# Softmax arrays in ringA with carries put in by masked operations, and the last nine bulk units filled with bo by ScalarE, with x added by the load

## The diff under test

- **Softmax arrays**: ex, xs, fwd and bwd lie in ringA; the wait for the bulk stores of ringC goes. The flags lie denser in ringB, the masks that hold 0 or -1e30 are bf16.
- **Carries**: two scans beside the pairs (groups 2 and 3) mark, per row, the columns that a carry from the row before (from_start) or the row behind (to_end) reaches; group 4 makes the additive forms of the masks. In the softmax the forward and backward results are combined right after the first scans, and each of the two carries is then put in by one scalar_tensor_tensor (mask with carry, then with the result). The second scans with carries go.
- **The end of the softmax**: reciprocal and product go in two parts, 512 and 384 columns; TensorE transposes the first part as soon as it is there, ScalarE copies its scores, VectorE those of the second.
- **The last nine bulk units** (35 to 43): ScalarE fills the buffer with bo, POOL issues a load that adds x to it (accum_op), SP stores. They use all four buffers in turn. VectorE's nine adds go, as do SP's loads of these units; POOL, which had nothing to issue between its last fetch and its first scatter, issues ten loads there. SP has the nine stores at other places.

The diff, cut to its core:

```diff
-        f_cont, f_next = (ringB[0:GH, k * GE:k * GE + GE // 2].bitcast(bf16) for k in range(2))
-        neg_cont, neg_next = (ringB[0:GH, k * GE:(k + 1) * GE] for k in range(2, 4))
-        xs, fwd, bwd, total = (ringC[0:GH, k * GE:(k + 1) * GE] for k in range(4))
-        ex = ringA[0:GH, 0:GE]
+        f_cont, from_start, f_next, to_end, neg_cont, neg_next, neg_start, neg_end = (
+            ringB[0:GH, k * GE // 2:(k + 1) * GE // 2].bitcast(bf16) for k in range(8))
+        ex, xs, fwd, bwd = (ringA[0:GH, k * GE:(k + 1) * GE] for k in range(4))
...
+        HAD = [EARLY // 2 + (MIDDLE - EARLY) // 3] * 2 + [(MIDDLE - EARLY) // 3, 0]
+
...
-            k = u - MIDDLE
-            n = (MIDDLE - EARLY) // 3
-            return (0, 1, 3)[k % 3], k // 3 + (EARLY // 2 + n if k % 3 < 2 else 0)
+            i, k = (0, 3, 1, 2)[(u - MIDDLE) % 4], (u - MIDDLE) // 4
+            return i, k + HAD[i]
...
             def bulk_store(u):
                 i, n = bulk_at(u)
-                sp.wait_ge(bulk_add[i], n + (1 if u < BULK else 2))
+                if u < MIDDLE:
+                    sp.wait_ge(bulk_add[i], n + 1)
+                else:
+                    sp.wait_ge(bulk_sum[i], 16 * (n - HAD[i] + (1 if u < BULK else 2)))
                 for piece, rows_out in bulk_pieces(u, ob, out):
                     sp.dma_start(rows_out, piece).then_inc(bulk_st[i], 16)
...
-            for u in range(EARLY, MIDDLE + CALM):
-                if u < MIDDLE and (u - EARLY) % 3 < 2:
+            for u in range(EARLY, MIDDLE):
+                if (u - EARLY) % 3 < 2:
                     a = 2 + (u - EARLY) // 3 * 2 + (u - EARLY) % 3
                     if a < G:
-                if u > EARLY:
-                    if u + 2 == MIDDLE + 2:
-                        sp.wait_ge(lag3, T)
+                if EARLY < u < MIDDLE - 2:
                     bulk_load(u + 2)
                 bulk_store(u)
+            for u in range(MIDDLE, MIDDLE + 4):
+                bulk_store(u)
 
             def attend(g, h, b, on):
-                u = MIDDLE + CALM + g
-                if 0 <= g and u + 2 <= BULK:
-                    bulk_load(u + 2)
-                if 0 <= g and u <= BULK:
+                for u in ((), (MIDDLE + 6, MIDDLE + 7), (MIDDLE + 8,))[g] if 0 < g < 3 else ():
                     bulk_store(u)
...
+                if g == 0:
+                    for u in range(MIDDLE + 4, MIDDLE + 6):
+                        bulk_store(u)
...
+            for u in range(MIDDLE, BULK + 1):
+                pool.wait_ge(bulk_bo, u - MIDDLE + 1)
+                for piece, rows_in in bulk_pieces(u, xb, x):
+                    pool.dma_start(piece, rows_in, accum_op=ALU.add,
+                                   max_dma_last_dim=BR * D * 2).then_inc(bulk_sum[bulk_at(u)[0]], 16)
             for i in range(4):
                 pool.wait_ge(bulk_st[i], 16 * BULK_STORES[i])
...
+            def fill(u):
+
+                i, n = bulk_at(u)
+                need(act, bulk_st[i], 16 * n)
+                k = BR if u < BULK else REST + 1
+                nc.scalar.copy(bulk[i][:, 0:k * D].rearrange("p (r d) -> p r d", d=D),
+                               bob[:, None, :].to_broadcast([P, k, D])).then_inc(bulk_bo, 1)
+
+            fill(MIDDLE)
+            act.wait_ge(lag3, T)
+            for u in range(MIDDLE + 1, MIDDLE + 4):
+                fill(u)
             act.wait_ge(act_sm, 1)
             nc.scalar.activation(ex, xs, ACT.Exp).then_inc(act_sm, 1)
 
-            act.wait_ge(s_al, 1)
+            for u in range(MIDDLE + 4, MIDDLE + 6):
+                fill(u)
+            act.wait_ge(al_ps, 5)
+            nc.scalar.copy(sc_all[:, 0:4, :, :], bank[4][:, 0:4 * GH].rearrange("p (j g n) -> p j g n", j=4, n=H)).then_inc(s_al, 1)
+            act.wait_ge(s_al, 2)
             for t in range(1, T, 2):
+                if t in (3, 5, 9):
+                    fill(MIDDLE + {3: 6, 5: 7, 9: 8}[t])
                 need(act, ag4, t - 2 * J + 1)
...
+                    nc.vector.tensor_tensor_scan(from_start, f_cont, f_cont, 1.0, ALU.mult, ALU.min).then_inc(s_reach, 1)
+                if g == 3:
+                    nc.vector.tensor_tensor_scan(to_end[:, ::-1], f_next[:, ::-1], f_next[:, ::-1], 1.0,
+                                                 ALU.mult, ALU.min).then_inc(s_reach, 1)
+                if g == 4:
+                    dve.wait_ge(s_reach, 2)
+                    nc.vector.tensor_scalar(neg_start, from_start, -1.0, BIG, ALU.add, ALU.mult)
+                    nc.vector.tensor_scalar(neg_end, to_end, -1.0, BIG, ALU.add, ALU.mult)
...
-            dve.wait_ge(bulk_st[2], 16 * BULK_STORES[2])
             dve.wait_ge(x_ps, 2)
...
                 flags = (neg_cont, neg_next) if is_max else (f_cont, f_next)
+                reach = (neg_start, neg_end) if is_max else (from_start, to_end)
                 o0, o1, init = (ALU.add, ALU.max, -BIG) if is_max else (ALU.mult, ALU.add, 0.0)
 
-                def scans(first_f, first_b):
-                    nc.vector.tensor_tensor_scan(fwd, flags[0], values, first_f, o0, o1)
-                    sm.link(nc.vector.tensor_tensor_scan(bwd[:, ::-1], flags[1][:, ::-1], values[:, ::-1], first_b, o0, o1))
-                scans(init, init)
+                nc.vector.tensor_tensor_scan(fwd, flags[0], values, init, o0, o1)
+                sm.link(nc.vector.tensor_tensor_scan(bwd[:, ::-1], flags[1][:, ::-1], values[:, ::-1], init, o0, o1))
 
                 nc.vector.tensor_copy(col[:, 0:1], fwd[:, GE - 1:GE])
                 nc.vector.tensor_copy(col[:, 1:2], bwd[:, 0:1]).then_inc(pe_sm, 1)
                 passes[0] += 1
-                add_unit(MIDDLE + 2 * passes[0] - 2)
+                dve.wait_ge(pe_sm, 2 * passes[0] - 1)
+                if not is_max:
+                    sm.link(nc.vector.tensor_tensor(bwd, bwd, ex, ALU.subtract))
+                sm.link(nc.vector.tensor_tensor(fwd, fwd, bwd, ALU.max if is_max else ALU.add))
                 dve.wait_ge(al_ps, 2 * passes[0] - 1)
...
-                add_unit(MIDDLE + 2 * passes[0] - 1)
                 dve.wait_ge(al_ps, 2 * passes[0])
                 sm.link(nc.vector.tensor_copy(carry[:, :], bank[3][0:GH, 0:2]))
-                scans(carry[:, 0:1], carry[:, 1:2])
+                for i in range(2):
+                    sm.link(nc.vector.scalar_tensor_tensor(fwd, reach[i], carry[:, i:i + 1], fwd, o0, o1))
 
             both_scans(xs, True)
-            sm.link(nc.vector.tensor_tensor(total, fwd, bwd, ALU.max))
-            nc.vector.tensor_tensor(xs, xs, total, ALU.subtract).then_inc(act_sm, 1)
+            nc.vector.tensor_tensor(xs, xs, fwd, ALU.subtract).then_inc(act_sm, 1)
             dve.wait_ge(act_sm, 2)
             both_scans(ex, False)
 
-            sm.link(nc.vector.tensor_tensor(bwd, bwd, ex, ALU.subtract))
-            sm.link(nc.vector.tensor_tensor(total, fwd, bwd, ALU.add))
-            sm.link(nc.vector.reciprocal(total, total))
-            sm.link(nc.vector.tensor_tensor(xs, ex, total, ALU.mult))
-            nc.vector.engine_nop().then_inc(pe_sm, 1)
-            dve.wait_ge(al_ps, 2 * passes[0] + 1)
+            for lo, hi in ((0, 4 * P), (4 * P, GE)):
+                sm.link(nc.vector.reciprocal(fwd[:, lo:hi], fwd[:, lo:hi]))
+                nc.vector.tensor_tensor(xs[:, lo:hi], ex[:, lo:hi], fwd[:, lo:hi], ALU.mult).then_inc(pe_sm, 1)
+            dve.wait_ge(al_ps, 2 * passes[0] + 2)
             nc.vector.memset(aT[1], 0.0)
-            nc.vector.tensor_copy(sc_all[:, 0:4, :, :], bank[4][:, 0:4 * GH].rearrange("p (j g n) -> p j g n", j=4, n=H))
-            sm.link(nc.vector.tensor_copy(sc_all[:, 4:J, :, :], bank[5][:, 0:3 * GH].rearrange("p (j g n) -> p j g n", j=3, n=H)))
-            nc.vector.engine_nop().then_inc(s_al, 1)
-
+            nc.vector.tensor_copy(sc_all[:, 4:J, :, :], bank[5][:, 0:3 * GH].rearrange("p (j g n) -> p j g n", j=3, n=H)).then_inc(s_al, 1)
+            dve.wait_ge(s_al, 2)
...
                     weigh(j)
-                    if j == 3 and 0 <= g and MIDDLE + CALM + g <= BULK:
-                        add_unit(MIDDLE + CALM + g)
...
-            pe.wait_ge(pe_sm, 5)
             for j in range(J):
+                if j in (0, 4):
+                    pe.wait_ge(pe_sm, 5 + j // 4)
                 ins = nc.tensor.transpose(bank[4 + j // 4][:, (j % 4) * GH:(j % 4 + 1) * GH],
                                           xs[:, j * P:(j + 1) * P], ident[0:GH, 0:GH])
-            ins.then_inc(al_ps, 1)
+                if j in (3, J - 1):
+                    ins.then_inc(al_ps, 1)
```

More of the change, by code:

```diff
@@ L27 @@
 MIDDLE = EARLY + 3 * G // 2
-CALM = 4
 PARTS = ((0, 4), (4, J))
@@ L195, in gnn_program @@
         st_q = sem2("q_stored_part")
+        bulk_bo, bulk_sum = sem("bulk_filled_with_bo"), [sem(f"bulk_x_added_by_load_{i}") for i in range(4)]
         bulk_ld, bulk_st, bulk_add = ([sem(f"bulk_{n}_{i}") for i in range(4)] for n in ("loaded", "stored", "added"))
@@ L203, in gnn_program @@
```

(2 more changed lines are left out.)

## What the kernel has to compute

```python
h = jnp.maximum(_layernorm(x), 0.0)
x = x + relu(segment_sum(edge_weight[:, None] * (h @ W)[src], dst))       # layer 0
h = jnp.maximum(_layernorm(x), 0.0)
Q, K, V = h @ Wq, h @ Wk, h @ Wv                                          # 8 heads of 32
score = einsum('ehd,ehd->eh', Q[dst], K[src]) / sqrt(32)
score = score + relu(edge_attr @ W1 + b1) @ W2 + b2
ex = exp(score - segment_max(score, dst)[dst])
alpha = ex / segment_sum(ex, dst)[dst]
x = x + segment_sum(alpha[:, :, None] * V[src], dst) @ Wo + bo            # layer 1
```

## Where the time went without the edit

| | |
|---|---|
| three runs | 919.46, 919.27, 913.96; median 919.27 us |
| the profiled execution | 915.22 us, of that its span 912.9 |
| busy share of the span | PE 76%, DVE 65%, POOL 54%, ACT 50% |
| DMA | 223.98 MB, 245 GB/s in the mean |
| POOL, output scatters | 98, of 990 ns in the mean |
| VectorE, L954, attention scans | 196, of 465 ns in the mean |

### Profiler output for the unedited kernel

One profiled execution on the slowest core, in us unless ns is written; L12 is line 12 of the kernel. 1 busy time (PEld: TensorE's weight loads), 2 busy tenths in 40 slices (PEclk: granted clock), 3 DMA queues, 4 the chain that ended last, 5 costly groups with the idle time before them and its releaser, 6 DMA issues.

```text
span 912.9 us, 13153 instructions
## 1 busy us (share of the span) xinstructions
PE 693.2 (76%) x3704; PEld 538.8 (59%) x3704; DVE 594.0 (65%) x1678; ACT 455.4 (50%) x1375; POOL 491.4 (54%) x422
## 2 busy tenths in 40 slices
PE   1458888879999999649999999999113777788840
PEld 0235666656666776438888888887012555566630
DVE  5469888887888765006755565565497768788730
ACT  1437878778888886314444444444003644555300
POOL 6888888887888620076656565520000000777774
PEclk9978999999999999969999999999555789999985
DMA  7778999998999975473788788888575554555621
GB/s 236 236 253 284 314 336 341 335 322 285 342 337 340 299 251 186 184 207 112 270 303 288 268 310 282 287 297 259 220 243 186 197 173 132 188 184 187 195 96 51
DMA packets 121913, 223.98 MB, mean 245 GB/s; under 512 B 27462, under 2 KB 100801, under 8 KB 110835
## 3 DMA queue, kind: packets, MB, share of 16 engines
q1 hardware_dynamic: 76994, 158.65, 52.3%
q0 software_dynamic: 18864, 38.81, 12.5%
q10 hardware_dynamic: 25984, 25.69, 8.1%
HBM read 133.05 MB, written 102.76 MB: 258 GB/s over the span
## 4 chain that ended last, share of the span: by engine, by line
PE 45%; DMA 20%; DVE 17%; issue 5%; ACT 5%; POOL 4%; ACTq 1%; SPq 1%; DVEq 0%; POOLq 0%
PE bank L972 39%; DMA out_x<-bulk 6%; DMA q<-ringC 5%; DVE small L954 4%; DMA out_x<-ringC 3%; DMA flags<-cont 3%; POOL out_x L498 2%; ACT ringB L601 2%; PE bank L1087 2%; DVE store L943 1%; PE bank L1068 1%; DVE bulk L288 1%; PE bank L1041 1%; DVE pz L739 1%; PE bank L1145 1%
## 5 line engine op out<-in xcount | busy, mean ns | idle before, releaser
L498 POOL DMA_INDIRECT out_x<-store,out_scatter x98 | 97.0, 990 | 203.4 <-DVE store L943 178.3
L453 POOL DMA_INDIRECT store<-h,slot_gather x98 | 134.2, 1370 | 116.8 <-PE bank L1087 64.9
L972 PE MATMUL bank<-Wkv_sb,small 128*128 128x256 f32 x784 | 187.2, 382 | 0.5 <-ACT small L623 0.5
L972 PEld LDWEIGHTS bank<-Wkv_sb,small 128*128 128x128 f32 x784 | 150.6, 192 | 21.4 <-ACT small L623 0.8
L972 PE MATMUL bank<-Wo_sb,small 128*128 128x256 f32 x392 | 114.1, 417 | 36.5 <-DVE store L943 36.5
L638 ACT ACTIVATE ringA<-store,scores 128x32 f32<-128x32 f32 x392 | 87.5, 308 | 97.2 <-PE bank L1145 69.6
L842 DVE TENSOR_TENSOR work<-bank,msgs 128x256 f32<-128x256 f32 x98 | 41.2, 421 | 134.5 <-PE bank L972 134.5
L453 POOL DMA_INDIRECT ringC<-in_x,dst_gather x98 | 92.6, 945 | 44.7 <-issue 25.4
L972 PE MATMUL bank<-Wq_sb,small 128*128 128x256 f32 x392 | 104.4, 390 | 9.1 <-ACT ringC L529 8.9
L954 DVE TENSOR_TENSOR_SCAN small<-flags,small,bank 128x128 f32<-128x128 bf16 x196 | 83.0, 465 | 40.3 <-PE bank L1145 34.6
L972 PE MATMUL bank<-W_sb,small 128*128 128x256 f32 x392 | 105.9, 395 | 0.0
(11 more groups left out here) (177 smaller groups left out, 1246.5 us busy)
## 6 DMA issues: line engine op xcount, KB each, us to landing
bulk<-in_x SPq DMA_DIRECT2D x34, 1152.0 KB, 7.0
out_x<-bulk SPq DMA_DIRECT2D x34, 1152.0 KB, 9.3
ringA<-q SPq DMA_DIRECT2D x14, 896.0 KB, 6.8
ringB<-x SPq DMA_DIRECT2D x14, 896.0 KB, 5.4
ringC<-in_x SPq DMA_DIRECT2D x7, 1152.0 KB, 8.3
out_x<-ringC SPq DMA_DIRECT2D x7, 1152.0 KB, 9.4
x<-ringB SPq DMA_DIRECT2D x14, 512.0 KB, 3.9
h<-ringB ACTq DMA_DIRECT2D x14, 512.0 KB, 9.3
```

The source lines that it names most:

```text
L453: pool.indirect_dma_start(to, None, table, bass.IndirectOffsetOnAxis(ap=at, axis=0), **more).then_inc(landed, 16)
L498: pool.indirect_dma_start(out, bass.IndirectOffsetOnAxis(ap=out_i[:, t:t + 1], axis=0), store[:, t * D:(t + 1) * D], None, bounds_check=N ...
L972: return nc.tensor.matmul(o, lhsT, rhs, start=start, stop=stop)
```

## Timing with the edit

The edit saved 4.5% of the run time.

| | before | after |
|---|---|---|
| median of the runs | 916.62 us (4 runs) | 872.63 us (871.12 to 874.82) |
| ratio | | 0.9554, interval 0.9499 to 0.9608 |
| profiled execution, span | 915.22, 912.9 | 874.82, 872.9 |
| TensorE's transposes of the scores, start | 639.62 | 641.38 |
| scores ready | 699.39 | 678.99 |

The forecast of 878 (range 852 to 906, faster) holds. The forty microseconds between the two spans lie in two places: VectorE's last add is 18.9 earlier (879.09 to 860.18), and the tail behind it is 21.1 shorter (33.8 to 12.7), because POOL has no backlog of scatters left. The rows of POOL after, as in the earlier trace rows: the first load that adds x, the first scatter, the last but two, which waits for VectorE's add, and the last, 1.6 us behind the end of the last add.

A forecast was written before the change was run, and what follows sets the result against it. Bound: POOL's scatter backlog at the end, starting when the last bulk store lands. Forecast: flags at 723.7, 83 tiles 131.1, low clock 6.2, last add 3.0, tail 11.84, and 2.3 give 878 us; range 852 to 906.

The forecast's parts named there:

- The wait for ringC: Ahead of the softmax: with its arrays in ringA the copies start at 640.65 instead of 651.76, -11.1 us.
- The pair loop: Pair groups 2 to 4: one more scan in group 2 is paid in full, +2.0 us (bounds 0 and 4).
- The softmax: Softmax up to the scores: -5.0 and -5.6 us in two passes, -1.4 at its end; scores ready at 678.3.
- The fills: ScalarE's fills for units 35 to 43: 2.2 us each, POOL's loads starting at 643.0.
- p: Time each of units 35 to 43 takes in the DMA engines: 9.2 us, between 6.6 and 11.3.
- The step that failed: which transfer is late: Attention's start: flags of group 2 land at 723.7, 17 us behind tile 14's 706.3; group 0's x1 rows hidden.
- signs of being right: Attention's start: SP waits for the store of unit 42 until about 717; flags release tile 14's scan.
- the clock term: After the flags pause TensorE restarts at the low clock: eight tiles at 2.35 in place of 1.58, 6.2 us.
- The sum: Whole time from tile 14 on: 723.7 + 131.1 + 6.2 + 3.0 + 11.84 + 2.3 = 878.
- The end: Output scatters: POOL's start at 724 and reach 851, ahead of the last add (864), no longer the bound.
- the slow add: Adding loads: DMA waits for each destination row before writing, nothing overlaps, p = 16, time 932; chance 0.12.
- The cheap add: Adding loads: the load hides its second read, p up to 7.5, time 855 to 865; chance 0.25 (below 868).

The follow-up runs named there:

- e3: The changed kernel with the masked operations undone, the softmax carries put in by second scans again; 871.83 us.
- e1: The changed kernel with POOL's loads of the last nine units as plain loads that do not add; 854.2 us.
- e6: The changed kernel with the adding loads cut into pieces of 2304 bytes in place of 4608; 870.71 us.
- e8: The changed kernel with only units 35 to 38 summed by adding loads, 39 to 43 by SP's plain load and VectorE's add; 866.5 us.
- e2: The changed kernel with the adding loads from unit 39 on held until the x1 rows of group 0 have landed; 878.64 us.
- e5: The changed kernel with bo of the last nine units added by POOL's own instruction, plain loads by SP, no fills; 887.33 us.

## Afterwards

### Why the prediction was right, step by step

**The wait for ringC** went as said: the first copy follows TensorE's transposes at once.

**The pair loop.** TensorE's idle time in group 2 went from 0.47 to 1.70, and from the group loop's first product of the q rows (400.71 before, 401.38 after) to that place it is 1.1 us longer. I had paid the scan in full with 2.0; half was still covered.

**The softmax.** From the transposes to the scores 37.6 us, where the working has 678.3 - 641.6 = 36.7. Masked operations 1.17 (said 1.13), the last part with the two reciprocals 8.8 (said 8.5). With the edge stage 0.7 later by drift, the scores are at 678.99 against 678.3. But e3 shows that 6.0 us of this gain, though real, move nothing: the waits behind it take them back.

**The fills** take 2.12 (said 2.2), the loads begin at 643.1 (said 643.0).

**p.** The first four sums land 8.5 us apart. The eighth, that of unit 42, was there when its store went out at 704.80, so over eight units p was (704.8 - 643.1)/8 = 7.7; taken was 9.2, between the bounds 6.6 and 11.3, and the term 8p was 12 us too large. An adding load alone moves 1.26 MB in 7 us of 89.2%, about 202 GB/s, 5.8 us for a unit; its store must lie in the rest. The Trainium skill, "Collectives: The Full Stack", section "Why ReduceScatter is half of AllGather", gave the prediction an estimate of 4.8 and 7.1 with the store; its direction (a second read at the cost of the rate) agrees with e1, where the landing falls from 17.3 to 9.1 without the add, but the measured unit is longer (7.7), and the time by it, 861, is too low. That a second read is what makes the add slow, no run here shows.

**The step that failed: which transfer is late.** The prediction has the x1 rows of group 0 landed at 688, 4 us behind tile 0's need, and the flags of group 2 holding tile 14 for 17 us. In after the x1 rows landed at 705, and the store of unit 42 went out at 704.80 (said 716.6), so SP did not wait for it until 717. The flags, asked for at 713.21, were there before tile 14 came, and no flags released its scan: both of these signs of being right failed. What I had wrong is the landing of a load of 1 KB rows beside adding loads: I gave it the time of an undisturbed one, and it has to take turns, packet for packet, with packets that hold an engine six times as long (0.335 against 0.059 us). e6 shows that the length of those packets counts, e8 that without them the same rows land in 8.5 us. Once x1 holds attention for 20 us, the flags are in time; once x1 is given way (e2), the flags wait of 10.5 us comes out.

That the forecast came so close is in good part luck. With the measured p its own sum gives 804.5 + 8 x 7.7 = 866, with flags landed at 704.8 + 0.4 + 6.7 = 711.9. The wait for x1, which it did not have, brought tile 14 at 725.11, 13.2 us behind that, and so within 1.4 of the 723.7 of the forecast; the clock term below, which did not come, took 6.2 off. What the forecast had right is that the adding loads would hold back what SP loads for attention's start: tile 14 by 17 us in its sum, by 725.11 - 706.3 = 18.8 measured.

**The clock.** I put 6.2 us for eight tiles at the low clock behind tile 14. The stretches of after (length, busy us of the engines, granted clock, DMA share, GB/s):

```profile
684.00:705.00 21.00, 2.33 (x7) 1.38 (x6) 0.85 (x2) 6.04 (x20) 1.56 (x2) 0.58 1.05 242
705.00:709.00 4.00, 3.22 (x9) 2.60 (x10) 2.27 (x7) 0.00 (x0) 0.00 (x0) 0.50 1.09 429
709.00:713.00 4.00, 3.44 (x15) 2.54 (x15) 2.83 (x9) 2.54 (x9) 1.19 (x2) 0.79 0.99 414
713.00:717.00 4.00, 3.41 (x21) 2.64 (x20) 3.07 (x9) 4.00 (x20) 0.58 (x1) 1.00 1.03 408
```

TensorE was busy for 2.33 of the 21 us of the pause; the clock stands at 0.50 (1.2 GHz) behind it and is full (2.4 GHz) from 713 on. The eleven tiles from 3 to 14 took 725.11 - 705.55 = 19.6 us, 2.2 more than at 1.58: a third of the term, and ahead of tile 14, not behind it. The term was mis-sized because the tiles of before from which I took it went under two low spells, one behind the softmax and one behind an add of VectorE: granted 0.50, 0.71, 0.50 and 0.73 from 699 to 703, 711, 715 and 719.

**The sum.** Tile 14 at 725.11 for 723.7 (+1.4, p and x1 together), no ramp behind it (-6.2), 83 tiles in 132.1 for 131.1 (+1.0), last add 3.0 as said, the tail 12.7 for 11.84 (+0.9), around the span 1.9 for 2.3 (-0.4): 878 - 3.3 = 874.8, the profiled execution.

**The end.** Attention and not POOL is the bound after, as said: the first scatter at 727.41 (said 724), and the scatters at the end wait for VectorE's adds (859.22). The rivals: the slow add needed p above 15.5. The cheap add (855 to 865) needed p up to 7.5, and 7.7 is hardly above it; what speaks against it is not p but that the add does cost: 202 GB/s for the adding load, and the 18 us of e1.

### What to carry to other kernels

A load that adds takes an addition off the compute engines, but here it moved 202 GB/s where plain transfers in the same place move 383 (e8), and what must land in the same stretch takes turns with its packets one for one: give it to as many units as the idle stretch holds and not to all (four in e8 were likely some 6 us better than nine). When a step on the path gets faster, ask which transfer has to be there next, and look for its landing time in a stretch that is as full as the new one will be. Compare profiles from an event behind the drift (here the transposes), or a difference is read where there is none, as in e6, whose span is 4.7 us shorter than that of after and its stretch 0.4.

### What had not been expected of the hardware

- Two queues with work share an engine one packet against one, at both lengths tried: 298 and 299 packets in 7 us of after, 707 and 707 in 10 us of e6, with 4.2 KB or 2.2 KB against 1 KB. The Trainium skill, "DMA: Bandwidth & Descriptors", section "Queues, rings and completion order", says that an engine goes round its queues by whole packets; the equal counts agree, though no run shows that its packet is the packet that the profile counts.
- The issue of a store can hold SP for 16.36 us (0.33 for most others; the same store took 8.55 in e6, 3.97 in e3 and 0.35 in e1 and e2). It happened while the x1 rows were on their way in the same queue, and what it waited for was not tested.
- POOL's plain add of 128 x 2304 values makes VectorE's operations with two operands in SBUF beside it wait for its end, short ones too (e5: 9.94 us for two scans of 112 values that took 0.60), but not its memsets or its copies of one column.
